# A gated linear layer and a long convolution on one core: the second half's kernel stores on ScalarE's queue

### Which function is being tuned?

```python
# x: (64, 32, 512); ids: (64,); length: (64,)
base   = x @ W.T
logits = x @ Wr.T + 5.0 * one_hot(ids, 8)          # two best of eight experts
gates  = softmax over the two best
lora   = sum over experts of gates * (x @ A[e].T) @ B[e].T
x      = x + base + 2.0 * lora
# then, for each of the 32 rows h, a causal convolution of length 512
K      = 2 * real(sum_n Ct[h, n] * exp(dtA[h, n] * arange(512)))
y      = irfft(rfft(x, 1024) * rfft(K, 1024))[..., :512] + x * D[h]
return x + where(arange(512) < length, y, 0)
```

### Which lines change?

The second half's four kernel stores and its copy inside DRAM are issued by ScalarE, between `gated_high(3)` and `first_layer(3)`, with semaphores of their own. ScalarE waits for the stores to land before it issues the copy, and SyncE waits for the copy where it issued it before. In SyncE's loop the loads of pair 8 + n come before the store of unit n.

```diff
--- before.py
+++ after.py
@@ -137,6 +137,7 @@
         s_dec_in, s_turns, s_lr, s_ksb, s_sel = (sem(n) for n in ("s_dec_in", "s_turns", "s_lr", "s_ksb", "s_sel"))
         s_x01, s_t12, s_t32, s_shared, s_both, s_joined = (
             sem(n) for n in ("s_x01", "s_t12", "s_t32", "s_shared", "s_both", "s_joined"))
+        s_kw2, s_kr2 = sem("s_kw2"), sem("s_kr2")
         s_logit, s_h, s_used, s_lgt, s_gt, s_sum, s_k, s_conv = (
             sem(n) for n in ("s_logit", "s_h", "s_used", "s_lgt", "s_gt", "s_sum", "s_k", "s_conv"))
 
@@ -181,20 +182,20 @@
             sp.dma_start(kpad[:, 0:P], zeros[:]).then_inc(s_kz, 16)
             sp.wait_ge(s_kz, 16)
 
-            def store_kernels(n):
-
-                sp.wait_ge(s_ksb, n + 1)
-                rows = kpad[bass.ds(n * BATCH, BATCH), P:KROW].rearrange("(j c) (a b) -> c a j b", c=COLS, b=HOP)
+            def store_kernels():
+
+                sp.wait_ge(s_ksb, 1)
+                rows = kpad[0:BATCH, P:KROW].rearrange("(j c) (a b) -> c a j b", c=COLS, b=HOP)
                 for c in range(COLS):
-                    sp.dma_start(rows[c], ksb[STEP * c:STEP * c + NA, n]).then_inc(s_kw, 16)
-                sp.wait_ge(s_kw, 16 * COLS * (n + 1))
-
-            def copy_kernels(n):
-
-                rows = kpad[bass.ds(n * BATCH, BATCH)]
+                    sp.dma_start(rows[c], ksb[STEP * c:STEP * c + NA, 0]).then_inc(s_kw, 16)
+                sp.wait_ge(s_kw, 16 * COLS)
+
+            def copy_kernels():
+
+                rows = kpad[0:BATCH]
                 src = bass.AP(tensor=rows.tensor, offset=rows.offset, ap=[[0, SPREAD], [KROW, BATCH], [1, KROW]])
-                sp.dma_start(shifts[:, bass.ds(n * BATCH, BATCH)], src).then_inc(s_kr, 16)
-                sp.wait_ge(s_kr, 16 * (n + 1))
+                sp.dma_start(shifts[:, 0:BATCH], src).then_inc(s_kr, 16)
+                sp.wait_ge(s_kr, 16)
 
             def load_toeplitz(q):
 
@@ -214,16 +215,15 @@
                 c0, c1 = (h0 % 2) * KB * B + o0 * B, ((h0 % 2) + nh - 1) * KB * B + o1 * B
                 sp.dma_start(y[h0 // 2][:, c0:c1], o).then_inc(s_y, 16)
 
-            store_kernels(0)
-            copy_kernels(0)
+            store_kernels()
+            copy_kernels()
             for q in range(SLOTS):
                 load_toeplitz(q)
-            store_kernels(1)
-            copy_kernels(1)
+            sp.wait_ge(s_kr2, 16)
             for n in range(len(UNITS)):
-                store(n)
                 if n < H // 2 - SLOTS:
                     load_toeplitz(SLOTS + n)
+                store(n)
             sp.wait_ge(s_y, 16 * len(UNITS))
 
         @block.gpsimd
@@ -385,6 +385,18 @@
                 if n:
                     act.wait_ge(s_lr, n)
                 S.activation(cs[:], turns[:], ACT.Sin, scale=TWO_PI).then_inc(s_cs, 1)
+
+            def second_kernels():
+
+                act.wait_ge(s_kz, 16)
+                act.wait_ge(s_ksb, 2)
+                rows = kpad[BATCH:H]
+                kernels_ = rows[:, P:KROW].rearrange("(j c) (a b) -> c a j b", c=COLS, b=HOP)
+                for c in range(COLS):
+                    act.dma_start(kernels_[c], ksb[STEP * c:STEP * c + NA, 1]).then_inc(s_kw2, 16)
+                act.wait_ge(s_kw2, 16 * COLS)
+                src = bass.AP(tensor=rows.tensor, offset=rows.offset, ap=[[0, SPREAD], [KROW, BATCH], [1, KROW]])
+                act.dma_start(shifts[:, BATCH:H], src).then_inc(s_kr2, 16)
 
             def shared_product(n):
 
@@ -436,6 +448,7 @@
             decays(1)
             rotations(1)
             gated_high(3)
+            second_kernels()
             first_layer(3)
             for n in range(FAST):
                 shared_product(n)
```

### What did one profiled run look like?

The page is one execution under the profiler, slowest core; times in us unless marked ns, Lnnn a source line. Parts: engine busy times, 40 slices in busy tenths (PEclk is TensorE's granted clock), DMA queues, the critical chain, the costliest instruction groups (busy, mean ns, idle before and its releaser), DMA issues.

```text
span 116.2 us, 2925 instructions
## 1 busy us (share of the span) xinstructions
PE 111.8 (96%) x1166; PEld 92.3 (79%) x1166; DVE 85.7 (74%) x214; ACT 41.9 (36%) x78; POOL 22.9 (20%) x59
## 2 busy tenths in 40 slices
PE   4999999999999999999999999999999999999991
PEld 4987788888888878788788888787888888888870
DVE  0057757798988879999989998040389989898852
ACT  5126622730860527993017990007201010101100
POOL 4113100060488888100003300003000000000000
DMA  2899999200000000000006089999263999999954
GB/s 68 190 289 260 347 420 429 96 6 3 0 0 0 3 0 0 3 6 0 0 11 226 6 242 287 299 291 285 57 226 101 254 301 363 374 390 369 396 202 167
DMA packets 10846, 20.23 MB, mean 174 GB/s; under 512 B 2192, under 2 KB 3248, under 8 KB 10416
## 3 DMA queue, kind: packets, MB, share of 16 engines
q1 hardware_dynamic: 10832, 20.04, 53.5%
HBM read 15.76 MB, written 5.59 MB: 184 GB/s over the span
## 4 chain that ended last, share of the span: by engine, by line
PE 95%; DVE 1%; POOL 1%; issue 0%; POOLq 0%
PE cv L820 11%; PE bank L770 10%; PE bank L773 9%; PE bank L772 9%; PE cv L822 6%; PE cv L864 4%; PE bank L756 4%; PE bank L784 3%; PE ps_h L728 3%; PE ps_h L734 3%; PE cv L712 3%; PE bank L786 3%; PE bank L785 3%; PE ps_h L731 3%; PE bank L760 3%; PE bank L763 3%
## 5 line engine op out<-in xcount | busy, mean ns | idle before, releaser
L770 PE MATMUL bank<-x_hi,w_hi 128*128 128x512 f32 x48 | 19.1, 399 | 0.0
L773 PE MATMUL bank<-x_lo,w_hi 128*128 128x512 f32 x48 | 18.7, 390 | 0.0
L772 PE MATMUL bank<-x_hi,w_lo 128*128 128x512 f32 x48 | 18.7, 390 | 0.0
L820 PE MATMUL cv<-x,g 128*64 128x256 f32 x120 | 18.1, 380 | 0.0
L372 ACT ACTIVATE x<-bank 128x512 f32<-128x512 f32 x16 | 9.6, 598 | 18.4 <-PE bank L786 17.2
L471 DVE TENSOR_TENSOR x_lo<-x,x_hi 128x512 fp32r<-128x512 f32 x16 | 12.6, 822 | 2.9 <-ACT x_hi L325 2.8
L599 DVE TENSOR_TENSOR cv<-cv,both 128x256 f32<-128x256 f32 x15 | 6.5, 433 | 9.1 <-PE cv L831 9.1
L310 POOL TENSOR_TENSOR x<-x 128x512 f32<-128x512 f32 x4 | 6.4, 1612 | 31.9 <-ACT x L372 31.9
L822 PEld LDWEIGHTS cv<-x,g 128*64 128x64 f32 x120 | 8.6, 137 | 4.4
L604 DVE COPY_PREDICATED x<-mask,cv 128x512 f32<-128x512 int32 (+1 forms) x16 | 11.4, 717 | 0.5
L822 PE MATMUL cv<-x,g 128*64 128x128 f32 x120 | 11.7, 273 | 0.0
(11 more groups left out here) (187 smaller groups left out, 209.4 us busy)
## 6 DMA issues: line engine op xcount, KB each, us to landing
g<-shifts SPq DMA_DIRECT2D x32, 256.0 KB, 5.9
y<-x SPq DMA_DIRECT2D x15, 256.0 KB, 5.5
x<-xt SPq DMA_DIRECT2D x3, 1024.0 KB, 9.1
shifts<-kpad SPq DMA_DIRECT2D x2, 640.0 KB, 4.2
x<-xt SPq DMA_DIRECT2D x4, 256.0 KB, 5.8
w_f<-wt SPq DMA_DIRECT2D x3, 256.0 KB, 5.6
w_f<-wt SPq DMA_DIRECT2D x2, 128.0 KB, 3.3
a_f<-at SPq DMA_DIRECT2D x1, 256.0 KB, 7.4
```

The costliest lines, as they stand in the source:

```text
L770: T.matmul(bank[o][:], w_hi[:, k, P * o:P * (o + 1)], x_hi[:, t % 2, k], start=(k == 0), stop=False)
L772: T.matmul(bank[o][:], w_lo[:, k, P * o:P * (o + 1)], x_hi[:, t % 2, k], start=False, stop=False)
L773: last = T.matmul(bank[o][:], w_hi[:, k, P * o:P * (o + 1)], x_lo[:, t % 2, k], start=False, stop=False)
L820: T.matmul(acc[c0:c0 + HALF, i], g[:, slot, i, c0:c0 + HALF], xh, start=True, stop=False)
```

### What were the times without the change?

| | before |
|---|---|
| median of 3 runs | 119.0 us (118.97 to 119.83) |
| profiled execution, own time | 118.0 us |
| its span | 116.2 us |
| PE busy | 111.8 us (96%) |
| DVE busy | 85.7 us (74%) |
| ACT busy | 41.9 us (36%) |
| POOL busy | 22.9 us (20%) |
| DMA moved | 20.23 MB, mean 174 GB/s |

### What was expected?

TensorE was taken to bound the kernel. A 3.5 us landing would start first_layer(3) at 81.9, past the free limit of 80.9, adding a stall of about 1.0 us to 119.0: 120.0 us, range 118.8 to 122.4.

### What happened to the run time?

| | before | changed |
|---|---|---|
| median (range, runs) | 119.1 us (118.37 to 120.54, 6) | 122.59 us (120.34 to 123.61, 6) |
| span of the profiled execution | 116.2 us | 121.0 us |
| PE busy | 111.8 us (96%) | 113.5 us (94%) |
| mean granted clock in that span | 1.000 | 0.986 |

The changed kernel is slower, clear of noise. The interval does not settle whether the loss is over 2%.

The account below looks back on a forecast made before the run.

Parts of the forecast that it names:

- TensorE bounds, and DMA order alone brings nothing: Whole kernel: TensorE, busy 96% of the span, waits for no transfer, so loads ahead of the stores of y bring nothing.
- The wait moves into ScalarE's order and uses up a slack of 2 us: ScalarE, ahead of first_layer(3): SyncE's harmless 6.0 us wait moves here; a start at 78.88 may slip to 80.9 at no cost.
- the last tile's results gate the convolution: ScalarE's first_layer(3), started at 78.88 before the change: its results were said to gate the convolution.
- I take 3.5 us for the landing: Second kernel stores on ScalarE's queue: landing estimated between bounds of 1.1 and 6.0 us, putting first_layer(3) at 81.9.
- The slack's own sum: Ahead of pair 2 on TensorE: 84.92 - 1.20 (VectorE) - 2.86 (first_layer(3), first shared product) = 80.9, latest free start.
- a stall of 1.0 us: TensorE before pair 2: first_layer(3) starting at 81.9 rather than by 80.9 stalls it about 1.0 us, never made up.
- within 1%: Whole kernel: the case of a time within 1% of the kernel before, chance 0.49.
- slower: Whole kernel: the case of a time slower by over 1%, chance 0.47.

### Why the prediction had the mechanism and missed the size

**The main cause, shown.** The changed kernel takes 122.6 us against 119.1 because ScalarE waits for four small stores to land before it moves the last linear tile out of the banks. That holds up the first shared product and VectorE's select, and TensorE stands idle for 2.5 us before the third pair of rows; in seven of ten runs its clock then falls, which costs another 1.7 us. With only that wait added to the kernel before, all DMAs on SyncE, the time was 123.5 us, against 118.65 for the kernel before beside it. With the change kept, but the wait and the copy put behind the tile's move and the first shared product, it was 118.9 us, against 118.5 for the kernel before beside it. A further half microsecond of the profiled span came behind the last select, in every trace where two engines issue DMAs.

**TensorE bounds, and DMA order alone brings nothing: right.** The loads put ahead of the stores of y, by themselves, gave 118.5 us, against 118.65 for the kernel before beside it, ratio 0.998 (0.992 to 1.003).

**The wait moves into ScalarE's order and uses up a slack of 2 us: right.** What held TensorE was the order of work on ScalarE. That the last tile's results gate the convolution, as the prediction put it, is not so for its start: TensorE took up the first two pairs at 80.73 and 82.78, before that tile's move began. The prediction let the last tile's move start at 80.9 at no cost. It started at 79.5 with the wait put behind the first shared product, with no stall, and at 83.9 with the wait ahead of it, with one.

**The step that failed first: "I take 3.5 us for the landing", on the ground that on a queue of their own the stores pass the backlog.** They took 5.8 us, nearly the 6 us of the shared queue. In the 3 us after their issue the loads' queue moved 453 packets and theirs none, and with half of the loads held back until the stores had landed, the same stores on the same queue took 1.1 us. A second queue did not let them pass. The Trainium skill has two sentences that bear on it. "DMA: Bandwidth & Descriptors", section "Issuing engines are not separate DMA queues", says that DMAs run on the same 16 DMA engines and interleave, whichever engine started them; the trace agrees from 80.5 on, where the loads' queue moved 73 packets and the stores' queue 52 in half a microsecond. The section "Queues, rings and completion order" of the same page says that each DMA engine takes turns between the queues that have work; by that, a turn of the stores' queue should show soon after their issue ended at 77.56 if they were at the engines by then, and none shows before 80.5. Here the measurement decides. Where the stores were held, ahead of the DMA engines or in them, no run here tells.

**The slack's own sum was a little too strict.** It allowed 2.86 us for the move of the tile and the first shared product, and 1.20 us for VectorE. By it a start at 83.9 gives a stall of 83.9 - 80.9 = 3.0 us; it was 2.5. The move and the product took 86.14 - 83.91 = 2.2 us and not 2.86, since all four banks were ready by then.

**The second term was not in the sum at all: the clock.** After 2.5 us of idleness the granted clock fell to 0.50 (1.2 GHz) while TensorE worked on the third pair, which took 3.87 us in place of 2.00, 1.7 us of it by the clock. With matmuls put into the stall the pair began just as late, took 2.15 us, and the mean clock never fell to 0.986; the profiled span went from 121.3 to 119.4 us. The Trainium skill's "TensorE: Matmul & The Clock Gate", section "What's actually happening", says that the clock gate follows how busy TensorE has been recently; the trace agrees, with 1.00 in the idle stretch and 0.50 in the one after it.

The predicted 120.0 us was thus 119.0 plus a stall of 1.0 us. What came was 2.5 us of stall, in most runs 1.7 us of clock, and half a microsecond at the kernel's end that the prediction did not have. The measured median of 122.59 us lies just over the predicted range's end of 122.4; by the ratio of the comparison, 1.0239, it would be 119.0 x 1.0239 = 121.8 us, inside it, but that ratio rests on two runs in which the clock did not fall. The direction, slower rather than faster, was the one forecast, though the two cases "within 1%" and "slower" were given nearly equal chances.

### What carries over to other kernels?

A wait for a DMA may be harmless on an engine that only issues DMAs and costly on one that computes: before moving an issue, find the next thing that the new engine does for others and how late it may start. Issue early and wait late; with that order the same move cost nothing (118.9 against 118.5 us). Price the landing by what was issued before it on either queue (5.8 us behind the loads, 1.1 us without them), not by its own size or queue, and add to a TensorE stall what the clock takes after it (here 1.7 us after 2.5 to 3.0 us of idleness, in most runs).

### What did the runs show of the hardware?

- Four stores of 8 KB on a queue of their own moved no packet for some 3 us while Toeplitz loads of 256 KB each, issued earlier on another queue, were being served; 5.8 us to landing against 1.1 us with those loads away. Once they began, both queues moved in the same stretches.
- The granted clock fell after TensorE had resumed, not in the idle time: 1.00 while it stood idle for 2.5 us, 0.50 soon after, back at 0.92 to 1.00 some 4 us after it resumed. It fell in seven of ten runs of the changed kernel (idle 2.5 us in the two profiled), in four of four with the wait alone (idle 3.0 us in the one profiled), in none of the four with matmuls in the gap, and in none of the 32 runs of the kernel before that the experiments ran beside (mean clock 0.996 or more).
- The stretch at half clock cost TensorE 1.7 us in each of the three profiled executions whose clock fell.
- The span ended 2.67 to 2.75 us after VectorE's last instruction in five traces in which ScalarE and SyncE both issued DMAs, 2.12 to 2.14 us in three in which SyncE alone did.
